# Products with V of two neighbouring head groups placed together

**Profiler page.** The page is one execution under the profiler, slowest core; times in us unless marked ns, Lnnn a source line. Parts: engine busy times, 40 slices in busy tenths (PEclk is TensorE's granted clock), DMA queues, the critical chain, the costliest instruction groups (busy, mean ns, idle before and its releaser), DMA issues. The chain is left out here.

```text
span 609.4 us, 12698 instructions
## 1 busy us (share of the span) xinstructions
PE 513.7 (84%) x5028; PEld 398.8 (65%) x5028; DVE 339.5 (56%) x937; ACT 212.1 (35%) x474; POOL 146.9 (24%) x160
## 2 busy tenths in 40 slices
PE   5188597969889999999998978798987999999970
PEld 4056475647666666666676655477777888888860
DVE  3456465555666777777767967775365121333214
ACT  2004244224434544544545535353521110213003
POOL 4000021002002102102122167200213764323440
PEclk9678898889989999999999999799999999999995
DMA  5989927594594694594566584555658734799214
GB/s 164 118 103 150 128 65 123 77 117 53 71 122 98 80 131 97 81 133 95 78 84 135 79 124 141 112 180 170 193 202 263 235 45 55 202 280 299 33 16 146
DMA packets 69383, 77.38 MB, mean 127 GB/s; under 512 B 24095, under 2 KB 62622, under 8 KB 66253
## 3 DMA queue, kind: packets, MB, share of 16 engines
q1 hardware_dynamic: 52456, 37.77, 42.6%
q10 hardware_dynamic: 10724, 33.51, 16.6%
q0 software_dynamic: 6144, 5.29, 5.2%
HBM read 38.74 MB, written 13.74 MB: 86 GB/s over the span
## 5 line engine op out<-in xcount | busy, mean ns | idle before, releaser
L966 DVE TENSOR_REDUCE negm<-nat 128x4 f32<-128x512 f32 (+2 forms) x192 | 120.1, 642 | 86.9 <-PE nat L546 84.6
L785 ACT ACTIVATE probs<-byk 128x512 f32<-128x512 f32 (+1 forms) x192 | 105.6, 563 | 114.8 <-PE byk L546 100.5
L546 PE MATMUL nat<-arena 96*128 96x128 bf16 (+2 forms) x512 | 74.5, 250 | 0.0
L546 PE MATMUL byk<-arena 99*128 99x128 bf16 (+2 forms) x512 | 72.2, 243 | 0.0
L546 PEld LDWEIGHTS nat<-arena 96*128 96x128 bf16 x512 | 47.3, 102 | 16.8 <-issue 3.5
L546 PEld LDWEIGHTS byk<-arena 99*128 99x128 bf16 x512 | 45.8, 99 | 17.8 <-issue 1.3
L542 PE MATMUL nat<-window_q,identb 128*128 128x384 bf16 (+1 forms) x96 | 36.4, 380 | 20.1 <-DMA arena<-parts_k 13.6
L1240 POOL TENSOR_TENSOR resk<-fk,parts_k 128x512 f32<-128x512 f32 x8 | 9.3, 1159 | 158.3 <-ACT fk L726 106.6
L542 PE MATMUL byk<-window_k,identb 128*128 128x384 bf16 (+1 forms) x96 | 34.3, 358 | 11.3 <-DMA arena<-mT 10.6
L673 PE MATMUL work<-woT,arena 128*128 128x160 f32 x256 | 40.2, 312 | 3.1 <-issue 2.5
L673 PEld LDWEIGHTS work<-woT,arena 128*128 128x128 f32 x256 | 36.7, 197 | 5.1 <-issue 4.4
(11 more groups left out here) (189 smaller groups left out, 884.7 us busy)
## 6 DMA issues: line engine op xcount, KB each, us to landing
arena<-parts_q SPq DMA_DIRECT2D x96, 128.0 KB, 4.8
arena<-parts_k SPq DMA_DIRECT2D x96, 128.0 KB, 5.3
arena<-in_ffn_wi ACTq DMA_DIRECT2D x12, 1024.0 KB, 5.5
arena<-in_ffn_wo ACTq DMA_DIRECT2D x12, 1024.0 KB, 8.8
expert_x<-ranked ACTq DMA_DIRECT2D x4, 650.0 KB, 4.9
xres<-in_x ACTq DMA_DIRECT2D x8, 256.0 KB, 6.1
token_y<-xres SPq DMA_DIRECT2D x8, 256.0 KB, 5.2
xres<-token_y SPq DMA_DIRECT2D x8, 256.0 KB, 3.2
```

The lines of the kernel that those rows point to most:

```text
L546: last = nc.tensor.matmul(bank[:, i * w:(i + 1) * w], lhsT, rhs, start=False, stop=(i == heads - 1), skip_group_check=True)
L785: nc.scalar.activation(dst, src, ACT.Exp, scale=0.25).then_inc(exp_ready, 1)
L966: V.tensor_reduce(dst, src, AX, ALU.max, negate=True).then_inc(nat_free[job % 2], 1)
```

**Old kernel.**

| | before |
|---|---|
| time, median of 3 runs | 610.03 us (609.68 to 610.89) |
| span of the profiled execution | 609.4 us |
| PE busy | 513.7 us (84%) |
| PEld busy (weight loads, beside PE) | 398.8 us (65%) |
| DVE busy | 339.5 us (56%) |
| ACT busy | 212.1 us (35%) |
| POOL busy | 146.9 us (24%) |
| `PV` matmuls (L610) | 1,024 matmul records, 55.1 to 444.3 us |

**Computes.**

```python
x = layernorm(x + self_attention(x))       # 16 heads of 16, causal, window of 64
x = layernorm(x + cross_attention(x, ctx)) # 16 heads of 16, causal; relu on q, k, v; its own residual and norm
x = layernorm(x + experts(x))              # 8 experts, the best 2 of each token, capacity 160, 2 groups of tokens

# in both attentions, for each head:
scores = q @ k.T / 4                       # masked
probs  = softmax(scores)
y      = probs @ v
```

**Modification.**

`PV` of the groups 0 and 1 both take slot 24.2 of the unit, and those of the groups 2 and 3 slot 30.2, in the units 0 to 13; before, the four took 22.2, 25.2, 28.2 and 31.2. The last two units keep their places. Since the list orders all engines, ScalarE's copy of `pv` moves with the second group of each pair.

```diff
         for g in range(G):
-            add(n0 + 22.2 - sooner + 3 * g if k < last - 1 else t_slot(k, 3 * g + 2) + (1.1 if g < G - 1 else 0.5), "PV", k, g)
+            add(n0 + 24.2 - sooner + 6 * (g // 2) if k < last - 1 else t_slot(k, 3 * g + 2) + (1.1 if g < G - 1 else 0.5), "PV", k, g)
```

**After the run.** Change in run time: +1.2%.

The changed kernel takes 615.87 us (median of 5 runs, 614.95 to 622.68), the one before took 609.81 us beside it (5 runs, 608.78 to 610.89): a ratio of 1.0121, 95% interval 1.0076 to 1.0166. It is slower, and outside the range.

The account below looks back on a forecast made before the run. TensorE was taken to bound the kernel during attention: 3 to 4 us saved by pairs, about 1 us of waits back, 1 to 2 us more waiting for exponentials, net about 3 us less: 607.0 us, range 603.3 to 610.3.

Parts of the forecast that it names:

- TensorE sets the pace: From 250 to 350 us TensorE is busy 92.87 of 100 us, so shortening its own row of work there shortens the kernel.
- A pair saves one switch, 0.1 to 0.15 us, 3 to 4 us in all: On TensorE, 56 groups become 28 pairs; each drops one way in and out between bf16 and f32 products, 0.1 to 0.15 us net.
- the 0.08 us forecast: Estimated saving going into a group of products with V on TensorE, with about as much going out.
- The pair stands before a score job that waited for VectorE, so about 1 us comes back: The pair precedes a score job that waited 0.42 us at 272.27; about 1 us of waits for maxima may come back.
- Waits for exponentials grow by 1 to 2 us, at worst 0.25 us a pair: TensorE's second group needs a newer exponential, and the next exponential waits for the first group: 1 to 2 us more allowed.
- The worst case of 613.5 us: Held-back exponentials stall TensorE 0.25 us in each of 28 pairs: 7 us lost against 3 to 4 gained; slower 0.15.

**Why the prediction was wrong.**

The prediction was 607.0 us, 603.3 to 610.3, and faster; the kernel took 615.87 us beside 609.81 us. **The main cause: the groups of products with V had stood in waits of TensorE for other engines. Where the first and third group of a unit left their places, these waits stand open, and the clock falls behind some of them.** The saving by the pairs is real, but smaller than that loss. With 22 groups computed a second time in the emptied places the kernel took 616.75 us, 0.9 us more than the changed kernel without them, and with the same 22 groups right beside the pairs 624.99 us.

- *TensorE sets the pace.* Right: its work hardly changed (512.6 us busy, 513.7 before), the kernel grew by its waits and its clock, and 22 more groups of products cost, by the medians, 9.1 us beside the pairs and 0.9 us in its waits.
- *A pair saves one switch, 0.1 to 0.15 us, 3 to 4 us in all.* Right in kind and sized too small. At full clock, in a self unit, a pair took 0.24 us less than two single groups: 0.10 us going in, near the 0.08 us forecast, and 0.14 us going out. In the units 4 to 11 the work at full clock fell from 170.93 to 166.47 us, and to 167.12 us in a second trace, with the pairs at the same places and a third buffer for part of the probabilities; less one group of about 0.75 us that the change puts behind the end of this stretch, that is 0.25 and 0.20 us for each of its 15 pairs. Had nothing else moved, 28 pairs would by these numbers have brought 5.6 to 7 us.
- *The pair stands before a score job that waited for VectorE, so about 1 us comes back.* In sum the waits of score products for maxima over the whole kernel went from 10.9 to 9.9 us, as forecast, but by luck. In the units 4 to 11 they fell in the cross units, from 2.7 to 1.9 us, and grew in the self units, from 2.1 to 4.4 us: there a group had stood on TensorE while VectorE spent 3.3 us on other work between two maxima, most of it a normalization, and the wait grew from 0.19 to 1.08 us.
- *Waits for exponentials grow by 1 to 2 us, at worst 0.25 us a pair.* **This step failed in size and in cause.** These waits of TensorE went from 5.0 to 11.5 us in all (4.3 and 0.7 before; 9.3 and 2.2 in the slowest run of the changed kernel), and to 10.1 us in the second trace. And they do not come from the exponential that waits for the product behind which it stands: that third buffer, which took this wait away, left the time at 617.13 us, though ScalarE's copies then wait 36.7 us for products in their place. Where TensorE waited 0.74 us for an exponential, ScalarE began its exponentials 0.59 us after the start of the score products ahead; in the kernel before, where TensorE did not wait, it was 0.57 us. It is late there because it issues two transfers first (0.45 and 0.54 us), as it did before; the third group had stood on TensorE meanwhile. The worst case of 613.5 us named came near by a wrong way.
- *The sum left out two terms.* **This failed too.** It had none for the waits that the groups at the old places covered: the router's products now wait 1.20 us for ScalarE's copy where they waited 0.41 us, because a group of 0.75 us no longer stands ahead of them. With the four groups at 24.2, 25.2, 30.2 and 31.2, thus moved but not paired, the kernel is slower by 1.52% (1.19 to 1.84%). And it had none for the clock. In the units 4 to 11 idle time went from 14.29 to 22.54 us and what the clock took from 1.72 to 8.52 us; less 4.46 us of work (3.71 us saved by the pairs and the one group behind the end), this is the 10.59 us by which the stretch is longer in the profiled run, the slowest of five. Idle time counts for most, 8.25 us, the clock for 6.80 us.

On the whole kernel the loss is smaller than in that one run. In the trace with the third buffer, whose profiled execution took 617.44 us at a median of 617.13, the stretch from the first score job of the first unit to that of the fifteenth is 7.20 us longer than in the kernel before: 9.5 us more idle time, 3.5 us more to the clock, 5.8 us less work, of which one group stands behind the end of the stretch.

Perfetto Trace Analysis in the Trainium skill ("Optimization Strategy") reads the same gap repeating on the engine that should be saturated as a possible lack of buffer space for the next tile. Here gaps repeat from self unit to self unit; a third buffer for part of the probabilities did not close them, and work in them did. The waits for maxima and exponentials do end when one of the two banks of `nat` or `byk` has been read, but more banks for scores were not tried, so the page's reading stays possible for them. TensorE: Matmul & The Clock Gate in the Trainium skill ("HAM oscillation — how this bites in real kernels") tells of a matmul kernel whose clock falls at each recurring wait, so that the work behind it starts slow. This case's traces agree that the work behind a wait can be slow, 5.09 us for 3.44 us, but it did not happen behind each.

**What to carry to other kernels.**

Before a block of work on the pacing engine is moved, look at what that engine would wait for at the old place if the block were not there: read the timelines of the other engines at that moment, and not only the waits that the trace shows, since a covered wait shows in no row. A saving per switch has to be weighed against the length of the block, here about 0.24 us a pair against waits that grew by 0.7 to 0.9 us. And the largest new row of the waits need not be the cause: give that wait what it lacks, see whether the time moves, and look where the waiting went.

**What the runs showed of the hardware.**

The clock's loss in the units 4 to 11 comes in steps of about 1.7 us: 1.72, 3.40, 5.16 and 8.52 us are about one, two, three and five of them. Close to one step is what the stretch behind the router's products lost, 5.09 less 3.44 us. It does not follow each wait of the same kind. In the changed kernel the router's products of one self unit waited 1.17 us and of another 1.20 us, and the stretch from its ninth score job to the third of the next unit was 1.41 us longer than before in the one and 0.43 us shorter in the other; in the trace with the third buffer it was 1.48 and 1.25 us longer, after waits of 1.21 and 1.20 us. The spread of the runs does not show this: the changed kernel's five spread over 7.7 us, those of the kernel before over 2.1, 2.6 and 5.9 us in three sets, and those with extra work beside the pairs, whose waits are open too, over 2.6 us. What decides whether a wait brings a fall was not tried.
